# Values one unit behind, and third and fourth maximum products further apart, in windowed attention

### What does this kernel compute?

```python
def _mha(x, W_in, b_in, W_out, b_out, mask):        # x: one window of 128 tokens
    q, k, v = heads(jnp.split(x @ W_in.T + b_in, 3, axis=-1))
    scores = jnp.einsum('bhqd,bhkd->bhqk', q, k) * scale + mask   # mask = triu(ones, 1)
    a = jax.nn.softmax(scores, axis=-1)
    o = jnp.einsum('bhqk,bhkd->bhqd', a, v)
    return merge(o) @ W_out.T + b_out
...
w = softmax(fusion_w)
x = layernorm(x + layernorm(w[0] * local_out + w[1] * global_out) * gamma + beta)
# then a token-shift FFN, linear attention and a gated FFN, each with residual and layernorm
```

### What does the change do?

On TensorE the values product moves from the front of the iteration (unit u - 2) to its end, behind the projection (unit u - 1). The scores follow the first two maximum products at once, the shift follows the scores, then come the output projection (every second unit), the third maximum product, and the mask; the fourth stands behind the two transposes. ScalarE reads the value sums ahead of the projected q, k and v. VectorE takes the fourth maximum after `copy_back` and `normalise`.

```diff
                     maximum(0)
                     maximum(1)
-                    if there(u - 2, UNITS):
-                        values(u - 2, b, (r - 2) % RING)
+                    if here:
+                        scores(u, r)
+                        shift(u, b)
                     if b == 1 and there(w - 2):
                         out_project(w - 2, i, G * (u + 1) + 1 if next_one else G * UNITS)
+                    maximum(2)
                     if here:
-                        scores(u, r)
-                    maximum(2)
-                    maximum(3)
-                    if here:
-                        shift(u, b)
                         mask()
                     if there(u - 2, UNITS):
                         turn_sums(u - 2)
                     if there(u - 3, UNITS):
                         turn_back(u - 3)
+                    maximum(3)
                     if there(u + 3, UNITS):
                         project(u + 3, 1 - b, i if b else 1 - i)
+                    if there(u - 1, UNITS):
+                        values(u - 1, 1 - b, (r - 1) % RING)
...
                         exp_scores(u, b, 0)
                         exp_scores(u, b, 1)
+                    if there(u - 1, UNITS):
+                        read_sums(u - 1)
                     if there(u + 3, UNITS):
                         read_qkv(u + 3, 1 - b, (r + 3) % RING)
-                    if there(u - 1, UNITS):
-                        read_sums(u - 1)
...
                         reduce_max(u + 1, 1 - b, 2)
-                        reduce_max(u + 1, 1 - b, 3)
                     if there(u - 3, UNITS):
                         copy_back(u - 3, (r - 3) % RING, w - 3 + b)
                     if there(u - 2, UNITS):
                         normalise(u - 2)
                     if next_one:
+                        reduce_max(u + 1, 1 - b, 3)
                         read_max(u + 1, 1 - b)
```

### What did one profiled run look like?

One profiled execution on the slowest core, in us unless ns is written; L12 is line 12 of the kernel. 1 busy time (PEld: TensorE's weight loads), 2 busy tenths in 40 slices (PEclk: granted clock), 3 DMA queues, 4 the chain that ended last, 5 costly groups with the idle time before them and its releaser, 6 DMA issues.

```text
span 1446.2 us, 49090 instructions
## 1 busy us (share of the span) xinstructions
PE 1359.8 (94%) x16602; PEld 1038.0 (72%) x16602; DVE 1133.4 (78%) x2839; ACT 937.5 (65%) x2027; POOL 1046.4 (72%) x1550
## 2 busy tenths in 40 slices
PE   6999999999999999998778999999988999999996
PEld 5777777777777777776545666666656888888885
DVE  6888888888888888886786999999985567666664
ACT  4666676766667676675544565565647777777774
POOL 3788888888888888886886999999963354344443
PEclk9999999999999999999997999999999999999999
DMA  4100000000000000000000000000000000000000
GB/s 105 62 14 15 11 15 11 15 14 11 15 11 15 12 13 15 11 11 2 0 1 1 1 0 0 0 0 0 0 2 1 8 15 11 10 15 15 7 15 22
DMA packets 32826, 18.07 MB, mean 12 GB/s; under 512 B 3600, under 2 KB 31376, under 8 KB 32784
## 3 DMA queue, kind: packets, MB, share of 16 engines
q1 hardware_dynamic: 31776, 17.07, 4.1%
q10 hardware_dynamic: 1008, 0.46, 0.1%
HBM read 13.33 MB, written 4.19 MB: 12 GB/s over the span
## 4 chain that ended last, share of the span: by engine, by line
PE 67%; DVE 18%; POOL 5%; issue 5%; ACT 2%; POOLq 2%; DVEq 1%; DMA 0%; SPq 0%; ACTq 0%
PE bank L670 22%; PE bank L434 9%; PE bank L464 9%; DVE bank L1283 5%; PE bank L419 5%; DVE prod L1274 5%; PE bank L443 3%; PE bank L471 3%; DVE kvl L1264 3%; PE bank L452 3%; PE bank L405 2%; PE bank L406 2%; PE bank L407 2%; PE bank L484 2%; POOL rs L1391 2%
## 5 line engine op out<-in xcount | busy, mean ns | idle before, releaser
L1097 DVE TENSOR_REDUCE m<-bank 128x4 f32<-128x512 f32 x512 | 328.9, 684 | 66.0 <-PE bank L419 64.0
L796 ACT ACTIVATE probs<-bank 128x1024 f32<-128x1024 f32 x256 | 248.1, 1021 | 194.2 <-PE bank L452 194.2
L1551 POOL TENSOR_TENSOR hal<-gated,hah 128x512 fp32r<-128x512 f32 x64 | 82.1, 1294 | 175.9 <-ACT hah L980 175.9
L1420 POOL TENSOR_TENSOR kx<-kT,cst 128x512 fp32r<-128x512 f32 x128 | 133.1, 1040 | 53.0 <-ACT kT L777 45.3
L1515 POOL TENSOR_TENSOR kv<-va,phi 128x1152 f32<-128x1152 f32 x64 | 157.3, 2458 | 8.9 <-DVE phi L1257 8.9
L434 PE MATMUL bank<-q,kf 32*128 32x128 f32 x4096 | 151.1, 284 | 0.6 <-ACT probs L796 0.6
L989 ACT ACTIVATE hid<-bank,scol 128x512 f32<-128x512 f32 x128 | 88.4, 691 | 86.5 <-PE bank L670 86.2
L464 PE MATMUL bank<-probs,vz 128*32 128x128 f32 x4096 | 138.4, 275 | 6.1 <-DVE on L1112 1.9
L434 PEld LDWEIGHTS bank<-q,kf 32*128 32x128 f32 x4096 | 126.7, 187 | 21.1 <-issue 13.6
L464 PEld LDWEIGHTS bank<-probs,vz 128*32 128x32 f32 x4096 | 104.6, 109 | 40.6 <-issue 36.0
L1475 POOL TENSOR_TENSOR kf<-kT,cst 128x512 f32<-128x512 f32 x128 | 133.0, 1039 | 0.0
(11 more groups left out here) (200 smaller groups left out, 3806.0 us busy)
## 6 DMA issues: line engine op xcount, KB each, us to landing
xTw<-in_xT SPq DMA_DIRECT2D x64, 64.0 KB, 1.8
X<-in_x SPq DMA_DIRECT2D x64, 64.0 KB, 1.9
out_y<-X SPq DMA_DIRECT2D x16, 256.0 KB, 2.3
w<-in_h1T SPq DMA_DIRECT2D x1, 1024.0 KB, 7.4
w<-in_h2T SPq DMA_DIRECT2D x1, 1024.0 KB, 10.2
cst<-in_cst SPq DMA_DIRECT2D x1, 392.0 KB, 4.9
w<-in_w3T SPq DMA_DIRECT2D x1, 256.0 KB, 2.7
w<-in_w1T SPq DMA_DIRECT2D x1, 256.0 KB, 3.5
```

The lines of the kernel that those rows point to most:

```text
L796: act.activation(probs[b][:, 2 * half:2 * half + 2].rearrange("p g j q -> p (g j q)"), S[:, half * 1024:(half + 1) * 1024], ACT.Exp).then_ ...
L1097: dve.tensor_reduce(m32[b][:, g, 0:J], M[:, g % 2 * 512:(g % 2 + 1) * 512].rearrange("p (j k) -> p j k", k=P), AX.X, ALU.max, negate=True) ...
L1420: pool.tensor_tensor(kx[r][:], kT[r][:].unsqueeze(1).to_broadcast([P, J, P]), cst[:, C_MK:C_MK + J].unsqueeze(2).to_broadcast([P, J, P]), ...
```

### How fast was the old version?

| what | value |
|---|---|
| median of 3 runs | 1446.9 us (1446.11 to 1447.8) |
| the profiled execution, its own time | 1448.06 us |
| its span | 1446.2 us |
| TensorE matmul busy, whole span | 1359.8 us (94%) |
| VectorE, ScalarE, GpSimd busy, whole span | 1133.4, 937.5, 1046.4 us |
| 200 to 300 us (attention): TensorE, VectorE, ScalarE, GpSimd busy | 98.68, 84.14, 69.96, 84.11 us |
| granted TensorE clock, 200 to 300 us | 1.00 |

### What did the forecast say?

TensorE was taken to bound attention. Per unit, 0.48 us more, 0.27 us net of the saving, plus 0.10 us made 0.37 us, 47 us over 128 units; less some 15 us, 32 us: 1479 us, range 1440 to 1506 us.

### What happened to the run time?

Run time went up by 8.0%.

The changed kernel takes 1562.9 us (median of 4 runs, 1561.6 to 1564.0) against 1447.0 us of the kernel before on the same chip: ratio 1.080, 95% interval 1.0782 to 1.0819. It is 115.8 us slower, 0.905 us for each of 128 units.

A forecast was written before the change was run, and what follows sets the result against it.

The forecast's parts named there:

- TensorE bounds the stage: Attention stage: TensorE bounds each unit of about 5 us, its groups following without a gap; removed VectorE or ScalarE waits give little.
- Slower through lost overlap: TensorE in attention: lone quarter-row products drain before products on all rows; 0.37 us a unit, 47 us, cut to 32; chance 0.70.
- The saving at the first two maximum products: First pair, now followed by scores, again on quarters of the rows: saves 0.21 us of draining.
- Shift, third and fourth maximum product together: Shift alone 0.22 us, third product 0.45 us, fourth 0.45 us: together 1.12 us against 0.64 us, 0.48 us more.
- The extra drain where the output projection parts shift from the third product: Every second unit, between shift and third product: one more drain of 0.21 us, 0.10 us in the mean.
- The 15 us for hiding: Whole kernel: some 15 us taken off, since drains may hide behind weight loads and values may start cheaper behind project.
- The dependences hold: New order: VectorE gets the fourth reduction before the transpose, and values is read after the exponentials; no size given.
- The way to the other side: Lone product costs only its 0.24 us stream; saved drain and cheaper values outweigh it: 0.1 us a unit, 1434 us; faster 0.24.

### Why was the prediction wrong?

**The main cause.** 115.8 us were lost, 0.905 us a unit. Attention is done in 128 units (one tile in one branch). From the starts on TensorE's timeline, 0.53 us a unit, about 68 us, is TensorE's own work that overlaps less and switches more between products on a quarter of the rows and products on all rows. Its largest piece is the fourth maximum product: standing alone it takes 0.43 us, and the products before and after it hold 0.09 and 0.11 us more, 0.63 us in all. An extra product that no engine waits for, 32 rows by 384 columns, put at that place in the kernel before, costs 56.6 us; the same on all 128 rows costs 9.9 us. The price of standing alone is shown by this; whether it is draining, or weight loads that no longer run ahead of their products, the runs do not separate. The other 48 us are waits: some 0.5 us in every second unit behind the output projection (removing it alone gave back 30.1 us) and 0.51 us in every fourth unit ahead of values (16.8 us idle in all, read from the trace; no run took it away by itself).

The Trainium skill states a rule that fits the first part, in TensorEngine Tiling (Array Packing), section Key Properties: "Mode switching requires drain: Changing tiling mode (not just tile) drains the TensorE". The two kernels with an extra product agree with it: 0.56 us from start to start with a change of rows on both sides, 0.18 us without one.

**TensorE bounds the stage: held.** Apart from 0.19 us in every second unit its products followed each other without a gap before, and what was added to its list came out in the time.

**Slower through lost overlap: held in kind, too small in size.** The prediction said that products of 32 rows which stand alone drain TensorE before a product on all rows can follow. It put the net loss, with one more drain in every second unit, at 0.37 us a unit and then took off 15 us in all for hiding, which left 32 us against the 68 us measured. With 68 us and no wait at all the time would be some 1515 us, above the range of 1440 to 1506 us. The terms measured:

- The saving at the first two maximum products, which scores now follow instead of values, was put at 0.21 us. Their hold on TensorE, up to the next start, fell from about 0.45 to 0.02 us, scores grew from 0.92 to 1.02 us: about 0.32 us saved.
- Shift, third and fourth maximum product together were to grow from 0.64 to 1.12 us. In a unit without output projection it is 0.42 us of shift, 0.41 us of third product and 0.63 us of fourth: 1.46 us. Two terms of this step were too small. Shift was put at 0.22 us and took 0.42 us (0.32 us in the unit at 393.08 us). The lone fourth product was put at 0.45 us and cost 0.63 us: the term counted the draining behind it but not that `turn_back` (the transpose before it) and the first projection product after it also start their successors later. The third product, put at 0.45 us, took 0.41 us.
- The extra drain where the output projection parts shift from the third product was put at 0.21 us. There shift and third product together took 0.91 and 0.93 us, 0.08 to 0.27 us more than in the units without it.
- The 15 us for hiding did not come. With an extra product of 32 rows the weight loads of it and of the next product began only with their products; with 128 rows they began 0.03 and 0.18 us earlier. The products ahead of values (the last projection product) and behind it (`turn_max`, the transpose of the row maxima) held TensorE 0.10 and 0.06 us longer instead. Both now stand beside values, whose products have 32 columns; no run took this apart.

**"The dependences hold": wrong, and the costlier miss.** The waits that the new order makes were put at nothing and cost 48 us; the overlap was put 36 us too low. The prediction checked that every result is ready in the right order, and the fourth reduction ahead of the transpose of the maxima. It did not check the banks. The output projection writes the bank that the third maximum product overwrites, and VectorE must first have added the bias from it. Before, scores (0.91 us) lay between the two and covered this; the change put them side by side, and TensorE stood still for 0.38 to 0.47 us. Letting the fourth product, which uses the other bank, go first in those units took the kernel from 1562.9 to 1532.8 us. Values, one unit closer to its producers, now needs the normalisation of the same iteration; in every fourth unit, where VectorE has an extra subtraction of 0.34 us in front, that ends too late, and TensorE stands idle for 0.44 us.

**The way to the other side** (a lone product costs only its stream, 0.24 us for 512 columns) fell: the extra product of 32 rows by 384 columns cost 0.56 us from start to start, against 0.18 us for the one on all rows.

**Why no part alone can be blamed.** The parts hold each other up. Three steps lead from the kernel before to the changed one. Moving only the fourth product costs 131 us (1577.8 us), because the transpose of the maxima then comes 0.40 us later, behind the fourth reduction, on top of the 0.63 us for overlap. Moving the shift up and the output projection in front of the third product as well costs another 42 us (1619.9 us). Moving values to the end then gives 57 us back (1562.9 us), since it covers the fourth reduction and the first pair no longer holds TensorE. With only the fourth product put back in the changed kernel it took 1605.5 us, since the fourth product and values then wait for VectorE's reductions and normalisation, which the distance had covered. The old order was good in two ways at once: values and scores covered the first two reductions, and so the third and fourth product could stand as a pair beside the shift, which also uses quarters of the rows.

### What carries over to other kernels?

Where TensorE is the bound and uses quarter-row products, keep them together: here one such product between full ones cost 0.56 us from start to start, three times what the same columns cost on all rows (56.6 against 9.9 us in the whole kernel). Before moving a product, list for each bank who wrote it last and who must still read it, and ask which work covers that read now; then ask the same of the new neighbours. Price a reordering by starts and not by durations, and undo parts of a coupled change only together with what they covered.

### What did the runs show of the hardware?

A product of 32 rows by 384 columns took more of TensorE's time than one of 128 rows by 384 columns at the same place, 0.37 us to the next start against 0.26 us, plus 0.20 against 0.03 us from the start of the product before it and 0.32 against 0.22 us in the product after it. With 32 rows its weight load and the next one began only with their products; with 128 rows they ran 0.03 and 0.18 us ahead. Two products of 32 rows on different quarters (the third and fourth of the kernel before) start within 0.02 us, and a pair holds TensorE as long as one alone does (0.43 to 0.45 us for the first pair ahead of values, 0.43 us for the lone fourth).
